# One matrix row for each node, and GpSimd fetching the rows that are filled

**Trace summary.** The page is one execution under the profiler, slowest core; times in us unless marked ns, Lnnn a source line. Parts: engine busy times, 40 slices in busy tenths (PEclk is TensorE's granted clock), DMA queues, the critical chain, the costliest instruction groups (busy, mean ns, idle before and its releaser), DMA issues.

```text
span 8102.8 us, 137853 instructions
## 1 busy us (share of the span) xinstructions
PE 5763.9 (71%) x42888; PEld 4300.4 (53%) x42889; DVE 4742.2 (59%) x10501; ACT 1520.3 (19%) x4267; POOL 4829.4 (60%) x5107
## 2 busy tenths in 40 slices
PE   3676766666756666666764877777777777787777
PEld 3666666666636666566664322222265555555555
DVE  5787888888848778888885000000055555555555
ACT  2111111111131111111110000000033333333333
POOL 1777777777627777777775111111037777777776
PEclk6656666666666655666565999999956666666666
DMA  6444454554544544545543999999923333232332
GB/s 194 79 83 82 81 82 82 82 83 79 88 153 82 84 81 81 83 79 83 82 81 94 424 426 415 426 414 426 416 64 81 82 82 82 81 82 81 83 81 68
DMA packets 795036, 1177.50 MB, mean 145 GB/s; under 512 B 617421, under 2 KB 645486, under 8 KB 766912
## 3 DMA queue, kind: packets, MB, share of 16 engines
q1 hardware_dynamic: 624379, 931.36, 37.4%
q0 software_dynamic: 164496, 230.86, 14.4%
q10 hardware_dynamic: 5684, 9.22, 0.4%
HBM read 919.30 MB, written 258.34 MB: 145 GB/s over the span
## 4 chain that ended last, share of the span: by engine, by line
POOL 39%; DMA 20%; issue 19%; PE 15%; DVE 5%; ACT 1%; DVEq 1%; POOLq 0%; SPq 0%; ACTq 0%
POOL arena L538 24%; POOL arena L570 15%; DMA arena<-B_d 13%; DMA arena<-tab,idx 6%; PE ps L985 5%; PE ps L1038 4%; PE ps L967 2%; DVE ps L1397 1%; DVE arena L1400 1%; DMA tab<-arena 1%; DVE arena L1398 1%; PE ps L1077 1%; PE ps L1092 0%; DVE pair L1361 0%; PE ps L1127 0%
## 5 line engine op out<-in xcount | busy, mean ns | idle before, releaser
L538 POOL DMA_INDIRECT arena<-tab,idx x3232 | 3058.0, 946 | 1167.8 <-issue 1118.3
L570 POOL DMA_INDIRECT arena<-tab,idx x1664 | 1581.7, 951 | 659.9 <-issue 621.4
L985 PE MATMUL ps<-arena 128*128 x6656 | 1356.4, 389 | 864.0 <-DMA arena<-tab,idx 796.9
L985 PEld LDWEIGHTS ps<-arena 128*128 128x128 f32 x6656 | 1294.3, 298 | 938.4 <-issue 937.6
L967 PE MATMUL ps<-arena 128*64 128x98 f32 x15872 | 1344.6, 346 | 466.0 <-DVE arena L1400 460.6
L967 PEld LDWEIGHTS ps<-arena 128*64 128x64 f32 x15872 | 1138.1, 204 | 619.0 <-DVE arena L1400 559.2
L1038 PE MATMUL ps<-arena,ev 128*64 128x512 f32 (+1 forms) x4836 | 1104.4, 603 | 349.4 <-DMA arena<-B_d 278.7
L1038 PEld LDWEIGHTS ps<-arena,ev 128*64 128x64 f32 x4836 | 391.7, 143 | 1061.9 <-issue 719.4
L1398 DVE TENSOR_TENSOR arena<-arena,ps 128x784 f32<-128x784 f32 x992 | 953.9, 962 | 0.0
L1397 DVE TENSOR_TENSOR ps<-arena,ps 128x512 f32<-128x512 f32 x992 | 682.9, 688 | 433.2 <-PE ps L967 432.9
L561 POOL DMA_INDIRECT ev<-emb_d,dvI x186 | 175.8, 945 | 1254.7 <-PE ps L1038 1032.6
(11 more groups left out here) (248 smaller groups left out, 4158.3 us busy)
## 6 DMA issues: line engine op xcount, KB each, us to landing
arena<-B_d SPq DMA_DIRECT2D x186, 3136.0 KB, 24.8
B_d<-arena SPq DMA_DIRECT2D x248, 784.0 KB
arena<-tab,idx POOLq DMA_INDIRECT x4896
arena<-rel_d SPq DMA_DIRECT2D x208, 256.0 KB, 3.3
tab<-arena SPq DMA_DIRECT2D x26, 1024.0 KB, 3.9
arena<-rec_d SPq DMA_DIRECT2D x63, 257.5 KB
attr_s<-arena SPq DMA_DIRECT2D x13, 512.0 KB, 3.2
arena<-attr_s SPq DMA_DIRECT2D x208, 32.0 KB
```

The source lines that it names most:

```text
L538: pool.indirect_dma_start(ring[:, at:at + D], None, table, bass.IndirectOffsetOnAxis(ap=idx[:, k % R, u:u + 1], axis=0)).then_inc(gather_o ...
L570: pool.indirect_dma_start(gat[:, r, k * 2 * D:(k + 1) * 2 * D], None, tab3, bass.IndirectOffsetOnAxis(ap=idx[:, r, k:k + 1], axis=0)).then ...
L985: ins = pe.matmul(ps[6 + r % 2][:, k * D:(k + 1) * D], S[:, r % 2, k, :], ring[:, bass.ds(at[k], D)], start=True, stop=True)
```

**Starting point.**

| what | value |
|---|---|
| time of the profiled execution | 8104.67 us |
| span in the profile | 8102.8 us |
| PE, DVE, GpSimd (POOL), ACT busy | 5763.9, 4742.2, 4829.4, 1520.3 us |
| PE matmuls of the hops (L1038) | 1104.4 us, 4,836 of them |
| matrix reads (`arena<-B_d`) | 186 of 3,136 KB |
| gathers of the two passes (L538) | 3,232, 3058.0 us busy |

**Task.**

```python
src = jnp.concatenate([_s, _d, _loop])
dst = jnp.concatenate([_d, _s, _loop])
_o = jnp.argsort(dst, stable=True)
edge_index = jnp.stack([src, dst])
h = jnp.maximum(_layernorm(x, axis=-1), 0.0)
x = x + _L0_gnn_ref(h, edge_index, ...)
h = jnp.maximum(_layernorm(x, axis=-1), 0.0)
x = x + _L1_gnn_ref(h, L1_gnn_weight, src, dst, edge_type_16)
h = jnp.maximum(_layernorm(x, axis=-1), 0.0)
x = x + _L2_gnn_ref(h, edge_weight, edge_index, 3)
h = jnp.maximum(_layernorm(x, axis=-1), 0.0)
x = x + _L3_gnn_ref(h, edge_index, edge_attr_8, ...)
...
def _spmm(edge_vals, edge_index, x):   # in _L2_gnn_ref, called three times
    dst, src = (edge_index[0], edge_index[1])
    msgs = edge_vals[:, None] * x[src]
    return jax.ops.segment_sum(msgs, dst, num_segments=x.shape[0])
```

**Change tried.** Edges of a tile whose destination already had edges in the tile before now go into that destination's row of the tile before. The row that would have begun the tile then stays empty. For this the setup has a new block on DVE (`windows`) that makes a second record (`recx`) for every tile, with the differences of columns and the weights of edges that move in or out; building a chunk's columns sums two matmuls for each field. In the hops the first four chunks are read as before; from then on GpSimd gathers the rows of a chunk by an index (`rowI`), which is out of bounds for an empty row. The embedding of an empty row comes from a row of zeros added to `emb_d`.

```diff
-    RW2 = 4 * P + 3
+    RW2 = 3 * P + 4
...
-        emb_d = dram("emb_d", (NP, D))
+        emb_d = dram("emb_d", (NP + 1, D))
...
-            sp.wait_ge(s_["weights_in"], 64)
-            sp.dma_start(rec2_d.rearrange("(p c) j -> p c j", c=NC), rec2f).then_inc(s_["rec2_out"], 16)
...
+            sp.wait_ge(s_["win_ok"], 1)
+            sp.dma_start(rec2_d.rearrange("(p c) j -> p c j", c=NC), rec2f[:, :, 0:RW2]).then_inc(s_["rec2_out"], 16)
+            sp.dma_start(recx_d.rearrange("(p c) j -> p c j", c=NC), XR).then_inc(s_["rec2_out"], 16)
...
+                sp.dma_start(recx, recx_d[bass.ds(t0, P), :]).then_inc(s_["recs_in"], 16)
...
-            for m in range(NH):
-                for c in range(NCH):
-                    u = m * NCH + c
-                    wait(sp, s_["hop_mm"], u - BUFS + 1)
-                    if c == BUFS - 2 and m > 0:
-                        sp.wait_ge(s_["emb_out"], 16 * (m + 1))
-                    if c == BUFS - 1:
-                        sp.wait_ge(ev_in[m * NCH % EVS], (m * NCH // EVS + 1) * 16)
-                    sp.dma_start(Bb[:, u % BUFS, :], B_d[c * P * COLS:(c + 1) * P * COLS].rearrange("(p x) -> p x", p=P)).then_inc(b_in[u % BUFS], 16)
+            for c in range(BUFS):
+                if c == BUFS - 1:
+                    sp.wait_ge(ev_in[0], 16)
+                sp.dma_start(Bb[:, c, :], B_d[c * P * COLS:(c + 1) * P * COLS].rearrange("(p x) -> p x", p=P)).then_inc(b_in[c], 16)
...
+            rows_of_B = B_d.rearrange("(n x) -> n x", x=COLS)
+
+            def hop_rows(u):
+
+                c = u % NCH
+                pool.indirect_dma_start(ev[:, u % EVS, :], None, emb_d,
+                                        bass.IndirectOffsetOnAxis(ap=dvI[:, c:c + 1], axis=0)).then_inc(ev_in[u % EVS], 16)
+
+            def matrix_fetch(u):
+
+                c = u % NCH
+                pool.wait_ge(s_["hop_mm"], u - BUFS + 1)
+                pool.indirect_dma_start(Bb[:, u % BUFS, :], None, rows_of_B,
+                                        bass.IndirectOffsetOnAxis(ap=rowI[:, c:c + 1], axis=0),
+                                        bounds_check=NCH * P - 1, oob_is_err=False).then_inc(row_in[u % BUFS], 16)
+
+            pool.wait_ge(s_["recs_in"], 32 * (NCH + 1))
             for m in range(NH):
+                if m > 0:
+                    matrix_fetch(m * NCH)
+                    matrix_fetch(m * NCH + 1)
                 pool.wait_ge(s_["emb_out"], 16 * (m + 1))
-                for c in range(NCH):
-                    u = m * NCH + c
-                    wait(pool, s_["hop_mm"], u - EVS + 1)
-                    pool.indirect_dma_start(ev[:, u % EVS, :], None, emb_d,
-                                            bass.IndirectOffsetOnAxis(ap=dvI[:, c:c + 1], axis=0)).then_inc(ev_in[u % EVS], 16)
+                hop_rows(m * NCH)
+                if m > 0:
+                    matrix_fetch(m * NCH + 2)
+                for c in range(1, BUFS):
+                    hop_rows(m * NCH + c)
+                if m > 0:
+                    matrix_fetch(m * NCH + 3)
+                for c in range(BUFS, NCH):
+                    matrix_fetch(m * NCH + c)
+                    hop_rows(m * NCH + c)
...
-                pe.matmul(ps[1][:, 0:1], rec_oh, recs[:, 4 * P + 2:4 * P + 3], start=True, stop=True).then_inc(s_["q_ps"], 1)
+                pe.matmul(ps[1][:, 0:2], rec_oh, recs[:, 3 * P:3 * P + 2], start=True, stop=True).then_inc(s_["q_ps"], 1)
 
             def record_columns(c):
 
                 pe.wait_ge(s_["q_ok"], c + 1)
+                first = ((recs[:, 0:P], rec_oh), (recs[:, P:2 * P], rec_oh), (recs[:, 2 * P:3 * P], rest_oh), (recx[:, 3 * P:4 * P], rest_oh))
+                second = (recx[:, 0:P], recx[:, P:2 * P], last_row, recx[:, 2 * P:3 * P])
                 for f in range(4):
-                    ins = pe.matmul(ps[1][:, f * P:(f + 1) * P], recs[:, f * P:(f + 1) * P], rec_oh, start=True, stop=True)
+                    pe.matmul(ps[1][:, f * P:(f + 1) * P], first[f][0], first[f][1], start=True, stop=False)
+                    ins = pe.matmul(ps[1][:, f * P:(f + 1) * P], second[f], last_oh, start=False, stop=True)
...
-                    pe.wait_ge(b_in[u % BUFS], (u // BUFS + 1) * 16)
+                    if u < BUFS:
+                        pe.wait_ge(b_in[u], 16)
+                    else:
+                        pe.wait_ge(row_in[u % BUFS], u // BUFS * 16)
...
-            dve.wait_ge(s_["rec2_out"], 16)
+            def windows():
+
+                dve.wait_ge(s_["ext_in"], 16 * 7)
+                dve.wait_ge(s_["weights_in"], 64)
+                dve.wait_ge(s_["rec_out"], 16 * 8)
+                own, after = ext[:, 0:NC + 1, :], ext[:, 1:NX, :]
+                hi_n, lo_n, src_n = ext[:, NX - 1, 0:P], ext[:, NX - 1, P:2 * P], extI[:, 2, :]
+                dve.tensor_copy(ext[:, 0, 2 * P:3 * P], extI[:, 0, :])
+                dve.tensor_copy(ext[:, NX - 1, 2 * P:3 * P], extI[:, 1, :])
+                chain(dve.tensor_scalar(hi_n, src_n, 1.0 / KC, 0.5 / KC - 0.5, ALU.mult, ALU.add))
+                chain(dve.tensor_scalar(hi_n, hi_n, 12582912.0, None, ALU.add))
+                chain(dve.tensor_scalar(hi_n, hi_n, 12582912.0, None, ALU.subtract))
+                dve.scalar_tensor_tensor(lo_n, hi_n, -float(KC), src_n, ALU.mult, ALU.add)
+                chain(dve.tensor_tensor(thr[:], own[:, :, 3 * P - 1], own[:, :, 3 * P], ALU.add))
+                chain(dve.tensor_tensor(thr[:], thr[:], after[:, :, 3 * P], ALU.subtract))
+                per_thr = thr[:].rearrange("p (c u) -> p c u", u=1).to_broadcast([P, NC + 1, P])
+                dve.tensor_tensor(ownL, own[:, :, 2 * P:3 * P], own[:, :, 3 * P - 1:3 * P].to_broadcast([P, NC + 1, P]), ALU.is_equal)
+                chain(dve.tensor_tensor(moved, after[:, :, 2 * P:3 * P], per_thr, ALU.is_equal))
+                both = XR[:].rearrange("p c j -> p (c j)")[:, 0:(NC + 1) * P].rearrange("p (c j) -> p c j", j=P)
+                chain(dve.tensor_tensor(both, moved, ownL, ALU.mult))
+                dve.tensor_scalar(padP[:], iotaP[:], float(-(-TILES // NC)), None, ALU.is_ge)
+                chain(dve.tensor_reduce(stay[:], both, AX.X, ALU.add))
+                chain(dve.scalar_tensor_tensor(emptyF[:], stay[:, 0:NC], 0.0, moved[:, 0:NC, 0], ALU.is_equal, ALU.mult))
+                chain(dve.tensor_scalar(emptyF[:], emptyF[:], padP[:, 0:1], None, ALU.max))
+                chain(dve.scalar_tensor_tensor(emptyF[:], start2[:], 1.0, emptyF[:], ALU.add, ALU.mult))
+                dve.tensor_scalar(rec2f[:, :, 3 * P + 1], emptyF[:], -1.0, 1.0, ALU.mult, ALU.add)
+                chain(dve.tensor_tensor(moved, moved, both, ALU.subtract))
+                into, out_of = moved[:, 1:NC + 1, :], moved[:, 0:NC, :]
+                w_last, w_own = XR[:, :, 2 * P:3 * P], XR[:, :, 3 * P:4 * P]
+                chain(dve.scalar_tensor_tensor(w_own, out_of, 0.0, rec2f[:, :, WC:WC + P], ALU.is_equal, ALU.mult))
+                chain(dve.tensor_tensor(w_last, ownL[:, 1:NC + 1, :], w_own, ALU.mult))
+                chain(dve.tensor_tensor(ownL[:, 1:NC + 1, :], into, ext[:, 2:NX, WC:WC + P], ALU.mult))
+                dve.tensor_tensor(w_last, w_last, ownL[:, 1:NC + 1, :], ALU.add)
+                chain(dve.tensor_tensor(XR[:, :, 0:2 * P], ext[:, 2:NX, 0:2 * P], rec2f[:, :, 0:2 * P], ALU.subtract))
+                for f in range(2):
+                    last = dve.tensor_tensor(XR[:, :, f * P:(f + 1) * P], XR[:, :, f * P:(f + 1) * P], into, ALU.mult)
+                chain(last)
+                dve.sem_inc(s_["win_ok"], 1)
+
+            windows()
...
-                dve.scalar_tensor_tensor(rec_oh, iotaN[:], ends[:, 1:2], begun_oh, ALU.is_lt, ALU.mult).then_inc(s_["oh_ok"], 1)
+                dve.tensor_scalar(last_oh, iotaN[:], ends[:, 1:2], None, ALU.is_equal)
+                dve.tensor_scalar(last_row, iotaN[:], 0.0, recs[:, 3 * P + 3:3 * P + 4], ALU.mult, ALU.add)
+                dve.scalar_tensor_tensor(rest_oh, iotaN[:], ends[:, 1:2], begun_oh, ALU.is_lt, ALU.mult)
+                dve.scalar_tensor_tensor(rec_oh, iotaN[:], ends[:, 1:2], begun_oh, ALU.is_le, ALU.mult).then_inc(s_["oh_ok"], 1)
...
-            chain(dve.tensor_scalar(dvI[:], dcolAll[:, 0:NCH], float(PAD_DST), None, ALU.min))
+            dve.tensor_scalar(skipF[:], rowsAll[:, 0:NCH, 1], 0.0, None, ALU.is_equal)
+            chain(dve.tensor_scalar(dvI[:], rowsAll[:, 0:NCH, 0], float(PAD_DST), None, ALU.min))
+            dve.scalar_tensor_tensor(rowI[:], skipF[:], float(NCH * P), stepV[:, 0:NCH], ALU.mult, ALU.max)
             dve.tensor_scalar(dvH[:], dvI[:], 7, None, ALU.logical_shift_right)
             chain(dve.tensor_scalar(dvI[:], dvI[:], P - 1, None, ALU.bitwise_and))
             chain(dve.scalar_tensor_tensor(dvI[:], dvI[:], float(NB), dvH[:], ALU.mult, ALU.add))
+            chain(dve.scalar_tensor_tensor(dvI[:], skipF[:], float(NP), dvI[:], ALU.mult, ALU.max))
             dve.sem_inc(s_["emb_ok"], 1)
```

(97 more changed lines are left out.)

**Outcome.** Change in run time: -2.7%.

The changed kernel takes 7877.15 us (median of four runs, 7873.5 to 7878.47) against 8100.16 us (four runs, 8088.22 to 8112.54): a ratio of 0.9725, 95% interval 0.9713 to 0.9736, 223 us less. The profiled executions have spans of 7871.7 and 8102.8 us, 231.1 us apart.

What follows compares the result with a forecast made beforehand. The prediction took matrix reads to bound the hops: 237 us saved there, less 45 us for the building stage and setup, gives 192 us less. It predicted 7,910 us, between 7,830 and 8,040; faster 0.84, within 0.2% 0.04, slower 0.12.

Steps and rivals of the forecast that it cites:

- The main cause: In the three hops: matrix reads bind, at 426 GB/s; rows left out in 182 of 186 chunks save 237 us.
- The size of a chunk: In the hops: a chunk reads 2.47 MB instead of 3.14, 5.9 us with node rows; put at 6.3 us.
- uneven shares of the DMA engines: In the hops: rows left out will not lie evenly over 16 DMA engines, raising a chunk from 5.9 to 6.3 us.
- the strongest way to slower: Hops' GpSimd fetches move 25 KB rows worse or leave one engine all its rows: 8.4 us a chunk, about 8,290; slower 0.12.
- The other half of that way: In the hops: fetches that GpSimd issues move 25 KB rows less well than the queue of before.
- The building stage: 62 chunks: added matmuls and DVE operations, some 92 and 65 us, mostly hidden behind GpSimd's gathers; charged 25 us.
- The setup: New DVE block works while projections keep PE; its 6 MB of writes go ahead of the column stage's; charged 20 us.

**Why the prediction was right.**

**The main cause.** The forecast was that the hops are bound by matrix reads and get shorter by the rows that are no longer read. That is what happened: with 102.0 of the 128 rows of a fetch still read, the three hops went from 1425.2 to 1181.0 us, which is more than the net 231 us between the two spans. With the merge and GpSimd's fetches kept, but every row fetched, a chunk was back at 7.64 us (7.60 before, 6.29 after) and the kernel took 8110.86 us, on a chip where the kernel before took 8079.92. When a fourth of the rows was left out besides, PE waited only 57.9 us in all three hops, nearly all of it at their starts, and the kernel took 7714.54 us. So the reads were the limit before and still are.

**The size of a chunk.** A chunk was put at 6.3 us, 5.9 for its bytes and 0.4 as a guess for uneven shares of the DMA engines, and the hops at 237 us less; they came to 6.29 us and 244 us. The total is right, its parts are not. 128 rows of 25,088 bytes are 3.21 MB, not the 3.14 of the forecast, so its filled rows are 2.53 MB, and with the node rows 2.56 MB take 6.0 us at 426 GB/s. Then 102.0 rows are read, not the 100.8 of 6,250 rows in 62 chunks, and the engines moved 417 GB/s: 2.59 MB, or 6.2 us. That leaves 0.1 us of the 0.4 for everything else, and the engines were busy for 1.00 of the hops. So uneven shares cost little, and that the guess made up for the other terms was luck.

**The uneven shares.** Named as the strongest way to slower were fetches that leave one DMA engine all its rows. The runs fit such a loss, but it did not bite here. With 24 fixed rows left out of each chunk, as a block or as a comb, 1.3% more was read than in the changed kernel, yet a chunk took 7.88 and 7.56 us. The empty rows of the changed kernel are beginnings of tiles, some five rows apart (6,250 filled rows for 1,612 tiles), so they lie at other rows from chunk to chunk, and the engines were busy for 1.00 of the hops; how many rows each engine carried was not seen. The other half of that way, a queue that moves 25 KB rows less well, fell: with every row fetched by GpSimd the engines moved 426 GB/s, the figure of before.

**The building stage.** It was charged 25 us, as most of some 157 us of added engine work would be hidden behind GpSimd. The two passes together became 1.2 us longer: all but that was hidden. The charge was too large, although the work was larger than forecast: the four matmuls added to each chunk are eight in the trace, so PE worked 82.5 us more for 32 chunks, or some 160 us for 62 (an estimate), and not 92. GpSimd's gathers and the gaps before them filled 2,266 of 2,300 us in the second pass, and a gather took 946 ns as before. This is the main reason why the kernel took 7877.15 us and not the 7,910 us forecast.

**The setup.** It was charged 20 us and cost 15.8 us, in the way foreseen: DVE's new block worked beside the projections (DVE was busy for 35.28 us between 75 and 112 us, 8.32 before), and then the first write of reordered edge attributes landed only after 19.03 us, issued behind the two records' 6 MB.

**The order of the node rows.** The profile puts PE's remaining wait down to the node rows. With them asked for ahead of the matrix rows the kernel took 7875.13 us and the wait was put down to the matrix rows. A wait names what came last, not what is scarce.

**The clock.** The granted clock of TensorE in the hops rose from 0.96 to 1.00 as PE waited less. Most chunks' matmuls took 5.58 us before and 5.55 after, but in the kernel before some took 7.28 us:

```profile
4520.13 7.28 PE L1038 MATMUL ps<-arena,ev 128*64 128x512 f32 x26 [2.04 <-DMA arena<-B_d]
4527.74 5.58 PE L1038 MATMUL ps<-arena,ev 128*64 128x512 f32 x26 [0.33 <-DMA arena<-B_d]
```

The chunk after such a one waited 0.33 instead of some 2.0 us and still started 7.6 us later. The slower matmuls were hidden behind the reads, so their going explains none of the gain.

**What to carry to other kernels.**

When a transfer bound stage reads rows of which some are known to be empty, a gather with their indices out of bounds saves their time, but only as far as no DMA engine keeps all its rows in every chunk: look at where the gaps lie (24 fixed rows of 128 gained next to nothing, 26 moving ones 17% of a chunk), not at the bytes alone. Work added to a stage that another engine paces is free while the slack holds (82.5 us of PE in one pass cost about nothing here). Once the reads shrink, the next limit is near: 5.49 us of matmuls under 6.29 us.

**What the runs showed of the hardware.**

- A row left out does not vanish: it remains as a packet under 512 B, and the count of packets is the same (190,704) whether 26 rows of a gather are left out or none.
- The profile's line of HBM bytes read is 931.97 MB in the changed kernel and in the runs with every row, 24 rows fewer and a fourth fewer alike, although their queues moved 1192.85 to 959.89 MB. That line doesn't follow what is left out; the queue's bytes do.
- Gathers of 25 KB rows issued by GpSimd, every row fetched, kept the DMA engines at 426 GB/s, as the plain reads had. In the changed kernel such a gather took 997 ns of GpSimd, against 963 ns for one of the 256 B node rows.
- Leaving out the last 24 rows of each chunk made the hops slower than leaving out none (7.88 against 7.64 us for a chunk). No run here says why.
